# Weight scales for the keys alone first, a setup of its own for the first row, and a reordered key tile

## The diff under test

- Setup: the key weights are loaded first and their maximum alone (DVE, in two halves) gives the key scale. The join over the partitions goes through TensorE (a transpose, and a matmul with ones) in place of POOL. Values, queries and the output weights get scales of their own later, the values and the last two from a sum of squares that ACT makes. The first halves of the split weights are waited for one by one.
- The ternary weights' first comparison becomes a Sign on ScalarE; the layer-norm sums of the projected weights move from the end of the setup into the first row's feed-forward tile. `nsel` and `bo_h` are made on ScalarE.
- All key tiles: the values leave PSUM through ScalarE and not DVE. In the later rows the transposes of the next tile stand between value projections and features, and the square sums inside the second value projection.
- First query tile of each row: the last sums of keys and values are added up there and no longer at the end of the key tile, the norm transposes stand ahead of those of the keys' sums, and the projections that fill gaps move by one place.

```diff
+            def layer_norm_sums():
+
+                pe.wait_ge(v_tern, 8)
+                for j in range(NJ):
+                    i = mm(tbank[0:6, :], lnp[:, j, :], wpj[:, j, :], j == 0, j == NJ - 1)
+                i.then_inc(pe_ab, 1)
...
-                pe.wait_ge(v_tern, 8)
...
+            def gather_max(p, columns):
+
+                pe.wait_ge(v_max, p + 1)
+                for i, c in enumerate(columns):
+                    ins = nc.tensor.transpose(small[0:1, (1 + i) * P:(2 + i) * P], mq[:, c:c + 1], ident32[:, :])
+                ins.then_inc(pe_gm, 1)
+
+            def spread_max(p, c0, c1):
+
+                pe.wait_ge(v_gm, p + 1)
+                mm(small[:, 96 + c0:96 + c1], ones32[0:1, :], gmx[0:1, c0:c1], True, True).then_inc(pe_gb, 1)
...
+            pe.wait_ge(g_const, 1)
+            gather_max(0, (0, 1))
+            spread_max(0, W_K, W_K + 1)
...
-                for i, (wa, xa) in enumerate(((0, 0), (1, 0), (0, 1))):
+                for i, (wa, xa) in enumerate(((0, 0), (0, 1), (1, 0))):
+                    if i == 2 and inside is not None:
+                        inside()
+                    if low is not None and wa:
+                        pe.wait_ge(v_wlo, low)
...
+                fill(1)
+                norms_T(4 * b, b)
                 for j in range(2):
                     kv_transposes(b, j)
-                norms_T(4 * b, b)
-                fill(1)
+                fill(2)
...
-                square_sums(32 * b + 4 * t, 8 * b + t, high=sqh0 if after_ffn else sqh)
+                project_v(u, off, 1, inside=lambda: square_sums(32 * b + 4 * t, 8 * b + t,
+                                                                high=sqh0 if after_ffn else sqh))
+                transpose_x(n + 1, 1)
+
+                def features(s):
+                    k_features(f, s, qk0 if after_ffn else qkT)
+
+                def query(g):
+                    if q_off is not None:
+                        project_T(snap(pe, b * PU + PI[0]), q_off, 0, (g,))
+
+                features(0)
                 project_v(u, off, 2)
+                transpose_x(n + 1, 2)
+                project_v(u, off, 3)
+                features(1)
+                kv_sums(n, u, 0)
+                transpose_x(n + 1, 3)
+                query(0)
+                features(2)
+                kv_sums(n, u, 1)
...
+            def setup_tile(t):
+
+                u, f, off = 8 * t, 8 * t, t * XS
+                pe.wait_ge(t_ev, 4 * t + 4)
+                if t == 0:
+                    pe.wait_ge(a_whi, 1)
+                    project_T(u, off, D, (0,), low=1)
+                    gather_max(1, (2, 3))
+                    project_T(u, off, D, (1,))
+                    spread_max(1, W_V, W_RF + 1)
+                    pe.wait_ge(a_whi, 2)
+                    project_T(u, off, D, (2,), low=2)
+                    project_T(u, off, D, (3,))
+                    pe.wait_ge(a_whi, 3)
+                else:
...
-                    transpose_x(n + 1, s)
...
+                if b == 0:
+                    layer_norm_sums()
                 ffn_tile(n0, off0, snap(pe, ((n0 + 1) % SLOTS) * XS), True, False,
-                         p_done=PU * b + PU + 2)
+                         p_done=PU * b + PU + 2, middle=layer_norm_rows if b == 0 else None)
+                if b == 0:
...
+            def high_weights(c, k, half=None):
+
+                w = wqkv[:, 0, :, c * D:(c + 1) * D] if c < 3 else wo[:, 0, :, :]
+                raw = region[c].rearrange("p (k n) -> p k n", k=KD)
+                r = slice(0, D) if half is None else slice(half * (D // 2), (half + 1) * (D // 2))
+                A(w[:, :, r], raw[:, :, r], ACT.Copy, scale=col(k)).then_inc(a_whi, 1)
+
+            def square_sum(c, i):
+
+                act.wait_ge(ld[c], 16)
+                A(ternary[1][:, c * RG:(c + 1) * RG], region[c], ACT.Square,
+                  accum_out=mq[:, i:i + 1]).then_inc(a_power, 1)
+
...
+            def sign(q, i):
+
+                c = ORDER[i]
+                act.wait_ge(v_thr, q + 1)
+                act.wait_ge(a_gpart, NJ * (q + 1))
+                A(ternary[q][:, c * RG:(c + 1) * RG], region[c], ACT.Sign, bias=thr[:, q:q + 1]).then_inc(a_sign, 1)
...
             act.wait_ge(v_scale, 1)
-            for c in (1, 2, 0, 3):
-                w, k = (wqkv[:, 0, :, c * D:(c + 1) * D], S_W) if c < 3 else (wo[:, 0, :, :], S_O)
-                A(w, region[c].rearrange("p (k n) -> p k n", k=KD), ACT.Copy, scale=col(k)).then_inc(a_whi, 1)
+            high_weights(1, S_WK, 0)
+            square_sum(2, 2)
+            high_weights(1, S_WK, 1)
...
+            def v_out(n, u, s):
+                act.wait_ge(p_full, u + 4 + s + 1)
+                act.wait_ge(pe_kv, 4 * n + s + 1)
+                act.wait_ge(p_free, u + 4 + s + 2)
+                A(vv[:, s, :, 0:DH], proj[s % 2][:, :].rearrange("p (h c) -> p h c", h=HEADS), ACT.Copy,
+                  scale=QK_DOWN).then_inc(p_free, 1)
...
+                v_out(n, u, 0)
+                v_out(n, u, 1)
+                v_out(n, u, 2)
...
+                exps(0)
...
+                v_out(n, u, 3)
+                exps(1)
...
+            def roots_of_sums(p, a, b):
+
+                dve.wait_ge(a_power, p)
+                row = mq[:, a:b].bitcast(I32)
+                then(v.tensor_scalar(row, row, 1, None, ALU.logical_shift_right))
+                return v.tensor_scalar(row, row, 1, 0x1FC00000, ALU.mult, ALU.add)
...
+            def make_ternary(q, i):
+
+                c = ORDER[i]
+                dve.wait_ge(a_sign, 4 * q + i + 1)
                 w = ternary[q][:, c * RG:(c + 1) * RG]
-                v.scalar_tensor_tensor(w, region[c], thr[:, q:q + 1], w, ALU.is_gt, ALU.subtract).then_inc(v_tern, 1)
...
-            for i, c in enumerate((1, 2, 0, 3)):
-                dve.wait_ge(ld[c], 16)
-                dst = mq[:, i:i + 1] if c < 3 else mx[:, 1:2]
-                ins = v.tensor_reduce(dst, region[c], AX.X, ALU.max, apply_absolute_value=True)
-                if i == 0:
...
+            absmax(mq[:, 0:1], region[1][:, 0:half])
+            x_scales(0)
+            absmax(mq[:, 1:2], region[1][:, half:]).then_inc(v_max, 1)
+            max_row(0, W_K, W_K + 1, ((0, 2),))
+            key_scale()
+            xT_out(0, 0, 0)
+            xT_out(0, 0, 1)
+            xT_out(0, 0, 2)
+            xT_out(0, 0, 3)
+            low_weights(0, 1, S_WK, 0)
...
-            def v_out(n, u, s):
-                dve.wait_ge(p_full, u + 4 + s + 1)
-                dve.wait_ge(pe_kv, 4 * n + s + 1)
-                v.tensor_scalar(vv[:, s, :, 0:DH], proj[s % 2][:, :].rearrange("p (h c) -> p h c", h=HEADS),
-                                QK_DOWN, None, ALU.mult).then_inc(p_free, 1)
...
                 split_low(u, h4, 0)
+                add_kv(b, snap(dve, 4 * b + TB - 1))
                 norms_out(4 * b)
+                square_low(h4, 0)
                 kv_blocks(b, 0)
                 kv_blocks(b, 1)
-                square_low(h4, 0)
                 for g in (1, 2):
...
-            low_weights(0)
-            low_weights(1)
-            dve.wait_ge(ld_rest, 48)
-            v.tensor_scalar(nsel[:, :, :], sel32[:, :, :], col(S_NS), None, ALU.mult)
-            then(v.tensor_scalar(bo_h[:, :], bo_h[:, :], 0.5, None, ALU.mult))
             for t in range(TB):
-                kv_tile(0, t, t, setup=t, first_q=t == TB - 1)
+                setup_tile(t)
```

More of the change, by code:

```diff
@@ L362, in row, with load_fc, load_proj @@
                     row_out(n3, 3)
-            for t in range(TB):
-                load_x(t + 1)
-                if t == 0:
-                    for i, c in enumerate((1, 2, 0, 3)):
[L368 to L375, removed]
+            def load_fc(i):
+                c = ORDER[i]
+                sp.wait_ge(v_wlo, i + 2)
+                sp.dma_start(region[c], w_fc[c * P:(c + 1) * P, :]).then_inc(ld[c], 16)
+            def load_proj(i):
+                c = ORDER[i]
+                sp.wait_ge(v_tern, i + 1)
+                sp.dma_start(region[c].rearrange("p (j n) -> p j n", j=4), w_proj[4 * c * P:4 * (c + 1) * P, :]
+                             .rearrange("(j p) n -> p j n", p=P)).then_inc(ld[c], 16)
+            load_x(1)
+            load_fc(0)
+            load_fc(1)
+            load_x(2)
+            load_fc(2)
+            load_fc(3)
+            load_x(3)
+            load_proj(0)
+            load_proj(1)
+            load_proj(2)
+            load_x(4)
+            load_proj(3)
             for b in range(B):
@@ L418, in xmov, with project_T @@
                 return xT[:, ds(off + (a * KD + k) * TOK, TOK)]
-            def project_T(u, off, first, groups=range(KD), banks=proj):
+            def project_T(u, off, first, groups=range(KD), banks=proj, low=None):
                 for g in groups:
@@ L430, in project_T, with project_v @@
                     ins.then_inc(p_full, 1)
[L432 removed]
```

(217 more changed lines are left out.)

361 lines of the change are left out of this document (190 added, 171 removed).

## What the kernel has to compute

```python
xn = _layernorm(x)
q, k, v = split(xn @ w_qkv.T)                       # 16 heads of 32
feature_map(y) = exp(y @ rf.T / 8 - norm(y))
kv  = einsum('bhnf,bhnd->bhfd', feature_map(k), v)  # sums over all 2048 tokens
den = einsum('bhnf,bhf->bhn', feature_map(q), feature_map(k).sum(axis=2))
s = (einsum('bhnf,bhfd->bhnd', feature_map(q), kv) / (den + 1e-6)) @ w_out.T + b_out
tern(W) = sign(W) * min(round(abs(W) / mean(abs(W))), 1)
h = layernorm(gelu(xn @ tern(W_fc).T)) * ln_w + ln_b
out = x + s * silu(h @ tern(W_proj).T)
```

## Baseline

| what | value |
|---|---|
| time, median of 3 (lowest to highest) | 2067.55 us (2065.64 to 2069.73) |
| the profiled execution's own time / its span | 2067.3 us / 2065.5 us |
| granted TensorE clock, mean of the span | 0.988 |
| TensorE matmul busy | 1962.8 us (95%) |
| VectorE busy | 1582.1 us (77%) |
| ScalarE busy | 983.8 us (48%) |
| GpSimd busy | 435.8 us (21%) |
| the chain that ended last, by engine | PE 83%, DVE 9%, issue 5%, ACT 2% |

### Profiler output for the unedited kernel

How to read it: one execution, slowest core, us unless ns; L and a number is a source line. 1 busy time by engine, 2 the same in 40 slices (tenths; PEclk the granted TensorE clock), 3 DMA queues, 4 the chain that set the end, 5 groups by cost and what they waited for, 6 DMA issues and landing times.

```text
span 2065.5 us, 39953 instructions
## 1 busy us (share of the span) xinstructions
PE 1962.8 (95%) x13720; PEld 922.3 (45%) x13752; DVE 1582.1 (77%) x2857; ACT 983.8 (48%) x1678; POOL 435.8 (21%) x427
## 2 busy tenths in 40 slices
PE   3888999999999999999999999999999999999997
PEld 1454344444455433444445543444445553344443
DVE  6888775688887677578897777568888878656889
ACT  3453434565543344455553344355554434345654
POOL 2333000022244200012244310002214430000222
PEclk9999999999999999999999999999999999999999
DMA  4130000011111000001111000001111100000012
GB/s 180 63 124 1 1 1 11 0 61 41 41 42 52 1 1 1 11 21 51 41 41 58 26 1 1 11 1 40 47 41 57 27 26 1 1 11 11 31 41 72
DMA packets 33403, 66.57 MB, mean 32 GB/s; under 512 B 3190, under 2 KB 3324, under 8 KB 32764
## 3 DMA queue, kind: packets, MB, share of 16 engines
q1 hardware_dynamic: 33276, 64.89, 9.3%
HBM read 48.10 MB, written 16.78 MB: 31 GB/s over the span
## 4 chain that ended last, share of the span: by engine, by line
PE 83%; DVE 9%; issue 5%; ACT 2%; POOL 0%; DVEq 0%; ACTq 0%; POOLq 0%
PE bank L384 82%; ACT arena L750 1%; DVE arena L1264 1%; PE bank L410 1%; DVE arena L1258 1%; DVE xT L1156 1%; DVE rt_t L1245 0%; DVE rt_y L1250 0%; DVE rt_t L1247 0%; DVE wqkv L1096 0%; DVE xat L1457 0%; ACT xat L750 0%; DVE arena L1217 0%; DVE nk L1648 0%; ACT wpj L750 0%
## 5 line engine op out<-in xcount | busy, mean ns | idle before, releaser
L384 PE MATMUL bank<-wpj,arena 128*128 (+1 forms) x2016 | 479.6, 379 | 4.5 <-ACT xat L750 1.1
L384 PE MATMUL bank<-xT,wfc 128*128 (+1 forms) x2048 | 481.8, 379 | 0.0
L750 ACT ACTIVATE arena<-bank 128x512 f32<-128x512 f32 (+1 forms) x536 | 307.9, 595 | 313.4 <-PE bank L384 291.4
L384 PE MATMUL bank<-xT,wqkv 128*128 128x512 f16 (+1 forms) x1536 | 355.6, 385 | 17.2 <-DVE xT L1156 6.8
L750 ACT ACTIVATE arena<-arena,wn 128x512 f16<-128x512 f32 x256 | 184.8, 722 | 288.0 <-PE bank L384 285.0
L1411 DVE SCALAR_TENSOR_TENSOR arena<-arena,wn 128x512 f16<-128x512 f32 x255 | 208.2, 816 | 137.2 <-ACT arena L750 132.0
L384 PEld LDWEIGHTS bank<-wpj,arena 128*128 128x128 f16 x2048 | 195.9, 98 | 253.6 <-ACT xat L750 18.2
L384 PEld LDWEIGHTS bank<-xT,wfc 128*128 (+1 forms) x2048 | 199.1, 98 | 241.2 <-issue 3.2
L384 PEld LDWEIGHTS bank<-xT,wqkv 128*128 128x128 f16 x1536 | 145.6, 99 | 211.6 <-issue 39.5
L1420 DVE TENSOR_TENSOR arena<-arena 128x512 f32<-128x512 f32 x239 | 212.3, 888 | 0.0
L384 PE MATMUL bank<-wqkv,xT 128*128 128x512 f16 x768 | 175.9, 383 | 4.0 <-DVE arena L1258 4.0
(11 more groups left out here) (179 smaller groups left out, 2223.0 us busy)
## 6 DMA issues: line engine op xcount, KB each, us to landing
S<-in_L_attn_x SPq DMA_DIRECT2D x17, 1024.0 KB, 5.3
out<-xat SPq DMA_DIRECT2D x64, 256.0 KB, 2.1
kvb<-in_L_attn_x SPq DMA_DIRECT2D x62, 256.0 KB, 2.7
S<-in_L_attn_w_qkv SPq DMA_DIRECT2D x3, 1024.0 KB, 7.5
S<-in_L_ffn_W_fc SPq DMA_DIRECT2D x3, 1024.0 KB, 4.8
S<-in_L_ffn_W_proj SPq DMA_DIRECT2D x3, 1024.0 KB, 8.0
xat<-in_L_attn_w_out SPq DMA_DIRECT2D x1, 1024.0 KB, 11.9
xat<-in_L_ffn_W_fc SPq DMA_DIRECT2D x1, 1024.0 KB, 4.9
```

Source lines behind the costliest of these rows:

```text
L384: return nc.tensor.matmul(o, lhsT, rhs, start=start, stop=stop, skip_group_check=True, **kw)
L750: return nc.scalar.activation(o, i, f, **kw)
```

## Expected

TensorE was taken as the bound except in the first row's setup and some later-row transitions. Gains of 20, 15, 5 and 10 us sum to 50 us; with a few lost to new waits, 2020 us, 8 in 10 between 2000 and 2042.

## On the chip

The kernel now needs 1.3% more time.

The changed kernel takes 2092.99 us (median of 4 runs, 2088.26 to 2101.72) against 2067.41 us for the kernel before: a ratio of 1.0128, 95% interval 1.0087 to 1.0169. It is slower by 25.6 us; 2020 us was forecast. The profiled execution, one of the two shorter of the four, has a span of 2086.6 us, against 2065.5 us before.

A forecast was written before the change was run, and what follows sets the result against it.

The forecast's parts named there:

- Projections from about 19 us in place of about 39: 20 us: First row's start: only the key region's maximum, a join and half a split precede the first projection; 20 us gained.
- 15 us of stalls and lost clock: Rest of the first row's setup: giving some of DVE's work to ScalarE was to save 15 us.
- 5 us for the layer-norm chain: End of the setup: layer-norm rows become a filler inside feed-forward, products staying on TensorE; 5 us gained.
- About 3 us back in each of three rows: Later rows, feed-forward to keys and keys to queries: about 3 us per row, some in the first; 10 us gained.
- ScalarE takes the value evictions in order ... each of 16 key tiles could lose about 4 us: Key tiles: evictions behind normalisation, ahead of exponentials, could lose 64 us against 50 gained, giving 2082 us; slower had chance 0.04.

## Afterwards

### Why the prediction was wrong

The main cause, shown by runs: the new order of the later rows' key tiles and of the first query tiles costs about 46 us, and the new setup gains only about 22 us. With that order put back and the new setup kept, the kernel took 2046.6 us; with it, 2093.0 us; the kernel before took 2067 to 2068 us. So of the 50 us forecast the setup gave 22 us in place of 40 us, and the rest cost 46 us in place of giving 10 us. One piece of the new order was tried alone: TensorE transposes the next tile's tokens from an operand that GpSimd writes, and with these transposes moved early in the kernel before (with the copies of their results on VectorE, and GpSimd's order, changed to fit) the time rose from 2067.3 to 2117.1 us. In the changed kernel the pieces do not simply add up, as the last point of the list shows.

- *"Projections from about 19 us in place of about 39: 20 us."* Nearly right. The first projection starts at 21.2 us where it started at 38.8 us: 17.6 us, and TensorE's idle time between 20 and 40 us fell from 17.6 to 2.1 us.
- *"15 us of stalls and lost clock, and 5 us for the layer-norm chain" in the rest of the setup.* Mostly wrong. The first query tile's first norm product came 25.4 us earlier in the run with the new setup alone (196.0 us, before 221.4 us). That is 7.8 us beyond the start, and the layer-norm part, which left this stretch, had taken 9.1 us there (203.1 to 212.2 us): of the 15 us for stalls and clock next to nothing is left. The layer-norm products, 5.6 us in all, came back in the first feed-forward stage, which grew from 236.7 to 242.3 us with TensorE busy in nearly all of it, so this part gave about 3.5 us. Moving work on a full TensorE saves only the waits around it. The stalls were replaced: in the changed kernel TensorE still waits 8.2 us in three places for the subtraction of key norms on VectorE, and 3.9 us for a sum of magnitudes that ScalarE ends at 149.5 us, hardly earlier than before (149.9 us); three of the four searches for a scale went to ScalarE, as sums of squares, and not two as was counted.
- *"About 3 us back in each of three rows", since VectorE was busy for 18.4 of 20 us while TensorE was idle.* This is the step that failed. It read a busy VectorE as the limit, took a lighter VectorE for a shorter stage, and put the moved transposes at nothing. VectorE did end most of TensorE's waits there (6.2 us in the second row's key stage) and did get 6.6 us lighter in it, and yet TensorE's idle time grew from 7.0 to 13.6 us, because the same diff moved the transposes from 19.8 us into a middle tile of the row's four key tiles to 10.5 us (counted from the projections of its last three groups of keys), while GpSimd finishes their operand at 12.4 us before and after. In that row the transposes waited 12.2 us, where they had waited 1.0 us. The step went by what moved and not by when each operand would be there; the trace of the kernel before showed both times.
- *"ScalarE takes the value evictions in order ... each of 16 key tiles could lose about 4 us."* The way named for a slower result, that moving the values out of PSUM holds ScalarE's other work up, was not the one. With the values back on VectorE and the transposes early, the time rose to 2120.5 us. The changed kernel lost 7 to 10 us in each later row's key stage of four tiles, some 2 us a tile, but to GpSimd and VectorE, which released the transposes late.
- The two pieces hid each other. With the transposes alone put back in the changed kernel it took 2082.1 us: 2.2 us of VectorE's row work for the feed-forward output, which had been moved between two subtractions of key norms, then held TensorE up 1.8 us in a middle tile. With that put back too, 2071.1 us.

The last 24.5 us, from 2071.1 to 2046.6 us, are shown only as a whole: first query tile, the query projections' place at the end of the key tile, GpSimd's order and the eviction engine were put back together. At the start of the second row's query tiles two waits of the changed kernel, of 2.1 us (ScalarE, which now splits a third group before its first exponentials) and of 1.7 us (VectorE, query squares), stand in place of one of 2.3 us and one of 0.6 us, and the stretch from the last sums to the feed-forward is 2.4 to 5.8 us longer in each later row. The traces show where the time lies, though not which edit is worth what: of the 22.5 us between the two spans (2067.4 and 2044.9 us), 17.3 us are in the stretches from the last sums to the feed-forward (4.9, 0.8, 5.8 and 5.8 us in the four rows) and 4.6 us in the three later key stages, where the value evictions, which no run moved alone, can at most have a part. Up to about 12 us of it is clock, an estimate from span times the share of the clock that was not granted: 28.9 us (2067.4 us at 0.986) against 16.4 us (2044.9 us at 0.992).

The waits bite in full because nothing passes a waiting product. The Trainium skill (TensorE: Matmul & The Clock Gate, Part 2: What happens when you issue a matmul) states that weight loads may be pulled ahead, but that the products themselves stay in program order. The trace agrees: behind transposes that waited 1.96 us, to 600.7 us, stood value products of the tile at hand, whose own bank VectorE had emptied by 598.0 us, and they started only after the transposes, at 601.2 us.

### What to carry to other kernels

Before an instruction is moved earlier on an engine that runs in order, read from the trace when its last operand is complete and when its output slot is free, both counted from the start of the tile; if that is later than the new place, the wait is paid by everything behind it, however idle the producing engine looks. A lighter engine shortens a stage only if its work ends the wait there, so compare the waits by releaser and not the busy shares. Time a large reordering in parts: here a gain of 22 us sat under a loss of 46 us, and undoing one part showed the next wait in place of the time.

### What was not expected of the hardware

The granted clock of TensorE fell behind some of the short waits and not behind others. In the second row's second key tile of the changed kernel TensorE waited 1.96 us for GpSimd, to 600.71 us, and the eight products behind the transposes took 3.54 us, 443 ns each. In the third tile, after the same work and the same wait, to 636.90 us, the eight took 1.89 us, 236 ns each (start us, us, what):

```profile
601.20 3.54 PE L406 MATMUL bank<-wqkv,xT 128*128 128x512 f16 x8
...
637.36 1.89 PE L406 MATMUL bank<-wqkv,xT 128*128 128x512 f16 x8
```

The windows of 10 us around them (the third figure from the end is the granted clock) show

```profile
600.00:610.00 10.00, 9.29 (x96) 5.09 (x96) 4.72 (x14) 0.60 (x1) 5.96 (x7) 0.83 0.01 2
...
630.00:640.00 10.00, 8.04 (x72) 4.20 (x71) 4.33 (x6) 5.26 (x9) 6.62 (x8) 1.00 0.00 0
```

that is, 0.83 on average for a stretch partly at the lower of the two levels (1.2 GHz) and partly at 2.4 GHz, against 1.00. So one and the same wait cost 2 us in one tile and about 3.6 us in another (1.96 us, and 3.54 us less 1.89 us).

The changed kernel's four runs spread over 13.5 us where those of the kernel before spread over 4.1 us. This spread goes with the clock: the two shorter runs had a mean granted clock of 0.988 and 0.989, the two longer ones 0.983 and 0.982, and span times clock, an estimate of the span at full clock, is 2060 to 2063 us in all four. Why the clock fell further in two of them stays open. The 21 us between the profiled executions of the two kernels are not of this kind: both had 0.988.
